# One stage over groups of five tiles for the finish of the attention sum, the moments and the gate of the second mixture

## The diff under test

`gat_finish`, the second mixture's `moments` and its `norm_dense` become one stage, `gat_front`. Per group of five tiles, VectorE divides, GpSimd adds the bias, ScalarE takes the exponential, VectorE combines min and max in one step into `tmp`, and GpSimd adds `tmp` to x; VectorE then does bn_stats and bn_aggr. The root is taken twice, for the first ten tiles and for the other fifteen. Normalizing moves to ScalarE, which for each tile also copies the transposed tile and the score. The bias row gets 1 added to it, the exponential a bias of -1, and the 1 of elu is subtracted from the row that `add_row` adds to x in an earlier stage.

```diff
@@ add_row
         pool.wait_ge(loaded, loads)
+        pool.tensor_scalar(row[:], row[:], -1.0, None, ALU.add).then_inc(added, 1)
+        pool.wait_ge(added, 1)
         pool.tensor_tensor(k.x[:], k.x[:], row[:].unsqueeze(1).to_broadcast([P, TILES, D]), ALU.add).then_inc(added, 1)
-        pool.wait_ge(added, 1)
+        pool.wait_ge(added, 2)
...
-def gat_finish(k, acc, tmp, bias):
+def gat_front(k, acc, tmp, bias, moe, xn_table):
...
+        part, count = TILES // RING, RING
+        groups = [slice(j * part, (j + 1) * part) for j in range(count)]
+        EARLY = 2
+        halves = [slice(0, EARLY * part), slice(EARLY * part, TILES)]
...
         @block.gpsimd
         def _(pool):
-            for piece in pieces:
-                pool.tensor_scalar(k.x[:, piece, :], k.x[:, piece, :], -1.0, None, ALU.add).then_inc(lowered, 1)
+            def add_bias(g):
+                pool.wait_ge(scaled, g + 1)
+                pool.tensor_tensor(heads(g), heads(g), b[:].unsqueeze(1).unsqueeze(1).to_broadcast(wide), ALU.add).then_inc(biased, 1)
+            def enter(g):
+                pool.wait_ge(raised, g + 1)
+                pool.tensor_tensor(k.x[:, groups[g], :], k.x[:, groups[g], :], tmp[:, groups[g], :], ALU.add).then_inc(entered, 1)
+            for g in range(count):
+                add_bias(g)
+            for g in range(count):
+                enter(g)
 
         @block.scalar
         def _(act):
-            for j, piece in enumerate(pieces):
-                act.wait_ge(biased, j + 1)
-                act.activation(tmp[:, piece, :], acc[:, piece, 0:D], ACT.Exp).then_inc(powered, 1)
+            def power(g):
+                act.wait_ge(biased, g + 1)
+                act.activation(tmp[:, groups[g], :], acc[:, groups[g], 0:D], ACT.Exp, bias=less[:]).then_inc(powered, 1)
+            def normalize(t):
+                if t >= RING:
+                    act.wait_ge(flipped, t - RING + 1)
+                    act.wait_ge(xn_stored[t % RING], 16 * (t // RING))
+                act.activation(xn[:, t % RING, :], k.x[:, t, :], ACT.Identity, bias=shift[:, t:t + 1],
+                               scale=k.rstd[:, t:t + 1]).then_inc(xn_ready, 1)
+            def turn(t):
+                act.wait_ge(flipped, t + 1)
+                if t >= 3:
+                    act.wait_ge(multiplied, t - 2)
+                act.copy(turned[:, t % 3, :], flips[t % 3]).then_inc(turned_back, 1)
+            def score(t):
+                act.wait_ge(multiplied, t + 1)
+                act.copy(moe.score[:, t, :], prods[t % 3]).then_inc(scored, 1)
...
+            for g in range(count):
+                power(g)
+            root(0)
+            act.wait_ge(normed, 1)
+            for t in range(TILES + 3):
+                if t == halves[1].start:
+                    root(1)
+                    act.wait_ge(normed, 2)
+                if t < TILES:
+                    normalize(t)
+                if 0 <= t - 1 < TILES:
+                    turn(t - 1)
+                if 0 <= t - 3 < TILES:
+                    score(t - 3)
+
+        @block.tensor
+        def _(pe):
...
+            for t in range(TILES + 1):
+                if t < TILES:
+                    flip(t)
+                if t >= 1:
+                    gate(t - 1)
 
         @block.vector
         def _(dve):
...
+            def raise_(g):
+                dve.wait_ge(powered, g + 1)
+                dve.scalar_tensor_tensor(tmp[:, groups[g], :], tmp[:, groups[g], :], 1.0, acc[:, groups[g], 0:D],
+                                         ALU.min, ALU.max).then_inc(raised, 1)
+            def spread(g):
+                tiles = range(groups[g].start, groups[g].stop)
+                dve.wait_ge(entered, g + 1)
...
+            for g in range(count):
+                scale(g)
+            for g in range(count):
+                raise_(g)
+            for g in range(count):
+                spread(g)
+                if g == EARLY - 1:
+                    vary(0)
+                if g == EARLY:
+                    settle(0)
+            vary(1)
+            settle(1)
...
-def mixture(k, moe, xn_table, y_table, func, softmax_first, result, add_norm, loads, out=None):
+def mixture(k, moe, xn_table, y_table, func, softmax_first, result, add_norm, loads, out=None, gated=False):
 
     nc = k.nc
-    moments(k, moe.name + "_ln", k.x, loads=loads[0:2])
-    norm_dense(k, moe.name + "_gate", moe.gate, moe.e, moe.score[:], xn_table=xn_table)
+    if not gated:
+        moments(k, moe.name + "_ln", k.x, loads=loads[0:2])
+        norm_dense(k, moe.name + "_gate", moe.gate, moe.e, moe.score[:], xn_table=xn_table)
```

More of the change, by code:

```diff
@@ L2128, in _, with heads @@
             run(dve, EG // G, Q, body)
-def gat_finish(k, acc, tmp, bias):
-    nc = k.nc
-    ctx, sem, sb = phase(k, "gat_finish")
+def gat_front(k, acc, tmp, bias, moe, xn_table):
+    nc, ps = k.nc, k.ps
+    ctx, sem, sb = phase(k, "gat_front")
     with ctx:
-        b, inv = sb("b", [P, HD]), sb("inv", [P, TILES, HEADS])
-        loaded, chain, biased, powered, lowered = (sem(n) for n in ("loaded", "chain", "biased", "powered", "lowered"))
+        b, inv, less = sb("b", [P, HD]), sb("inv", [P, TILES, HEADS]), sb("less", [P, 1])
+        stats, mv, shift = sb("stats", [P, TILES, 6]), sb("mv", [P, TILES, 2]), sb("shift", [P, TILES])
+        var = sb("var", [P, TILES])
+        xn, turned = sb("xn", [P, RING, D]), sb("turned", [P, 3, D])
+        loaded, chain, scaled, biased, powered, raised, entered, normed = (
+            sem(n) for n in ("loaded", "chain", "scaled", "biased", "powered", "raised", "entered", "normed"))
+        varied, rooted = sem("varied"), sem("rooted")
+        xn_ready, flipped, turned_back, multiplied, scored = (
+            sem(n) for n in ("xn_ready", "flipped", "turned_back", "multiplied", "scored"))
+        xn_stored = [sem(f"xn_stored{r}") for r in range(RING)]
+        part, count = TILES // RING, RING
+        groups = [slice(j * part, (j + 1) * part) for j in range(count)]
+        EARLY = 2
+        halves = [slice(0, EARLY * part), slice(EARLY * part, TILES)]
+        wide = [P, part, HEADS, HD]
+        flips, prods = [ps[:, j, 0:D] for j in range(3)], [ps[:, 3 + j, 0:moe.e] for j in range(3)]
         block = ctx.enter_context(nc.Block())
-        part = TILES // RING
-        pieces = [slice(j * part, (j + 1) * part) for j in range(RING)]
-        wide = [P, part, HEADS, HD]
+        def heads(g):
+            return acc[:, groups[g], 0:D].rearrange("p t (n d) -> p t n d", d=HD)
         @block.sync
@@ L2145, in _ @@
             sp.dma_start(b[:], bias.partition_broadcast(P)).then_inc(loaded, 16)
+            for t in range(TILES):
+                sp.wait_ge(xn_ready, t + 1)
+                sp.dma_start(xn_table[t * P:(t + 1) * P, :], xn[:, t % RING, :]).then_inc(xn_stored[t % RING], 16)
+            for r in range(RING):
+                sp.wait_ge(xn_stored[r], 16 * (TILES // RING))
         @block.gpsimd
         def _(pool):
-            for piece in pieces:
-                pool.tensor_scalar(k.x[:, piece, :], k.x[:, piece, :], -1.0, None, ALU.add).then_inc(lowered, 1)
+            def add_bias(g):
+                pool.wait_ge(scaled, g + 1)
+                pool.tensor_tensor(heads(g), heads(g), b[:].unsqueeze(1).unsqueeze(1).to_broadcast(wide), ALU.add).then_inc(biased, 1)
@@ new lines, in score, with root @@
+            def score(t):
+                act.wait_ge(multiplied, t + 1)
+                act.copy(moe.score[:, t, :], prods[t % 3]).then_inc(scored, 1)
+            def root(j):
+                act.wait_ge(varied, j + 1)
+                act.activation(var[:, halves[j]], var[:, halves[j]], ACT.Sqrt).then_inc(rooted, 1)
+            act.wait_ge(scaled, 1)
+            for g in range(count):
[12 more added lines that the diff above has]
+                    score(t - 3)
@@ new lines, in _, with flip, gate @@
+        @block.tensor
+        def _(pe):
+            def flip(t):
+                pe.wait_ge(xn_ready, t + 1)
+                if t >= 3:
+                    pe.wait_ge(turned_back, t - 2)
+                for half in range(2):
+                    last = pe.transpose(flips[t % 3][:, half * P:(half + 1) * P], xn[:, t % RING, half * P:(half + 1) * P], k.ident[:])
+                last.then_inc(flipped, 1)
+            def gate(t):
+                pe.wait_ge(turned_back, t + 1)
+                if t >= 3:
+                    pe.wait_ge(scored, t - 2)
+                for half in range(2):
+                    last = pe.matmul(prods[t % 3], turned[:, t % 3, half * P:(half + 1) * P], moe.gate[:, half, :],
+                                     start=(half == 0), stop=(half == 1))
+                last.then_inc(multiplied, 1)
+            pe.wait_ge(moe.small, SMALL_LOADS)
+            for t in range(TILES + 1):
[3 more added lines that the diff above has]
+                    gate(t - 1)
@@ L2160, in _, with scale, vary, settle @@
```

(33 more changed lines are left out.)

## What the kernel has to compute

```python
# third block: attention sum, bias, elu, residual
w = e / jnp.maximum(rowsum, EPS)[src]
heads = [segment_sum(w[:, hd:hd + 1] * x[dst], src, num_segments=N) for hd in range(H)]
out = jax.nn.elu(jnp.stack(heads, axis=1) + b)
x = x + out.reshape(N, H * 64)

# fourth block: layer norm, gate, experts
m, v = mean(x), var(x)
xn = (x - m) / jnp.sqrt(v + eps)
logits = xn @ gate_w + gate_b
probs = jax.nn.softmax(logits)
...
```

## Baseline

| what | us |
| --- | --- |
| time, median of three runs | 2808.64 |
| the profiled execution, its time / its span | 2807.49 / 2805.6 |
| `gat_finish`: its first VectorE step begins | 2381.25 |
| the bias row is there, the first division begins | 2384.08 |
| the last step of `gat_finish` begins (1.49 long) | 2423.57 |
| `moments`: 25 bn_stats, from 2426.30 | 8.27 |
| 25 bn_aggr, from 2434.60 | 1.76 |
| `norm_dense`: the first tile is normalized from | 2438.43 |
| two later tiles begin to be normalized at | 2454.77 and 2455.94 |
| the last score is copied out (0.17 long) from | 2469.03 |
| the 25 bn_stats of an earlier stage, beside a GpSimd addition, from 1756.03 | 8.26 |

### Its profile

One profiled execution on the slowest core, in us unless ns is written; L12 is line 12 of the kernel. 1 busy time (PEld: TensorE's weight loads), 2 busy tenths in 40 slices (PEclk: granted clock), 3 DMA queues, 4 the chain that ended last, 5 costly groups with the idle time before them and its releaser, 6 DMA issues. The chain is left out here.

```text
span 2805.6 us, 48549 instructions
## 1 busy us (share of the span) xinstructions
PE 2241.3 (80%) x13987; PEld 1707.9 (61%) x13988; DVE 1672.1 (60%) x5058; ACT 755.6 (27%) x2091; POOL 1233.7 (44%) x1235
## 2 busy tenths in 40 slices
PE   5899888668998999899529998268787877239996
PEld 2222333237887888788529994156666666238993
DVE  7999999963332323222574435757777777873335
ACT  0399677322111111000223323121111110232331
POOL 0267000005761772575025551157777775215550
PEclk7699999879999999999559996578888887559996
DMA  3000122142433433332432223041111111002224
GB/s 76 1 1 1 69 90 94 45 125 83 121 94 101 126 95 108 108 102 53 167 133 71 72 69 110 6 150 30 29 30 30 30 29 21 32 15 66 67 69 148
DMA packets 230516, 201.24 MB, mean 72 GB/s; under 512 B 57899, under 2 KB 203391, under 8 KB 230361
## 3 DMA queue, kind: packets, MB, share of 16 engines
q1 hardware_dynamic: 158664, 131.01, 14.9%
q0 software_dynamic: 38816, 48.30, 6.7%
q10 hardware_dynamic: 32880, 19.99, 2.3%
HBM read 136.81 MB, written 61.88 MB: 71 GB/s over the span
## 5 line engine op out<-in xcount | busy, mean ns | idle before, releaser
L1207 PE MATMUL ps<-big 128*128 128x256 bf16 (+1 forms) x5625 | 637.9, 274 | 17.8 <-DMA big<-convs_held 17.8
L1207 PEld LDWEIGHTS ps<-big 128*128 128x128 f16 x5625 | 551.8, 98 | 93.0 <-DMA big<-convs_held 18.6
L2025 POOL DMA_INDIRECT gat_sum_msg<-gat_table,gat_sum_idx x416 | 393.1, 945 | 198.0 <-issue 124.9
L1159 POOL DMA_INDIRECT order_packed<-edges,order_at x416 | 397.7, 956 | 141.7 <-issue 137.0
L2059 PE MATMUL ps<-big,gat_sum_hot 128*128 128x260 f32 x832 | 261.5, 470 | 90.3 <-DVE big L2115 90.3
L2059 PEld LDWEIGHTS ps<-big,gat_sum_hot 128*128 128x128 f32 x832 | 179.4, 232 | 153.2 <-DVE big L2115 125.3
L847 PE MATMUL ps<-big 128*128 128x400 f16 x992 | 211.6, 339 | 35.4 <-DVE big L817 23.0
L1768 PEld LDWEIGHTS ps<-moe_experts_x_t,moe_experts_w 128*128 128x128 f32 x1920 | 228.4, 195 | 4.9 <-issue 1.9
L1768 PE MATMUL ps<-moe_experts_x_t,moe_experts_w 128*128 128x128 f32 x1920 | 229.0, 279 | 1.1 <-DVE moe_experts_x_t L1720 1.1
L1779 PE MATMUL ps<-big,moe_experts_hid_t 128*128 x960 | 217.8, 380 | 3.4 <-ACT moe_experts_hid_t L1706 3.3
L2115 DVE TENSOR_TENSOR big<-big,ps 128x260 f32 x416 | 176.8, 425 | 64.8 <-issue 30.4
(11 more groups left out here) (392 smaller groups left out, 3359.3 us busy)
## 6 DMA issues: line engine op xcount, KB each, us to landing
big<-counts SPq DMA_DIRECT2D x120, 480.0 KB, 5.4
counts<-big SPq DMA_DIRECT2D x100, 200.0 KB, 1.9
big<-in_L_ffn_w SPq DMA_DIRECT2D x8, 2048.0 KB, 13.4
pieces<-big ACTq DMA_DIRECT2D x75, 192.0 KB
big<-in_L_ffn_W SPq DMA_DIRECT2D x4, 2048.0 KB, 16.8
big<-y_table SPq DMA_DIRECT2D x28, 256.0 KB, 7.5
order_packed<-edges,order_at POOLq DMA_INDIRECT x416
gat_sum_msg<-gat_table,gat_sum_idx POOLq DMA_INDIRECT x416, 2.4
```

The source lines that it names most:

```text
L1159: pool.indirect_dma_start(out=slots.packed[:, c:c + 1], out_offset=None, in_=edges[:, :], in_offset=bass.IndirectOffsetOnAxis(ap=slots.at[ ...
L1207: last = pe.matmul(sums[u % 2][:, 0:width], adj[:, jj % 2, w, i * P:(i + 1) * P], part[:, n % 2, q, w, 0:width], start=(w == 0 and q == 0) ...
L2025: pool.indirect_dma_start(out=msg[:, g, c, :], out_offset=None, in_=table[:, :], in_offset=bass.IndirectOffsetOnAxis(ap=idx[:, g, c:c + 1] ...
```

## Forecast, written ahead of the run

Nothing later overlaps the stretch from 2381.2 to 2469.2 us, so its losses are the kernel's. The new stage and ScalarE-bound loop end 7.4 us earlier, the lowered row costs 0.8: net 6.6, 2802.0 us, range 2793 to 2808.

## Timing with the edit

Run time stayed within half a per cent, down by 0.24%.

The changed kernel takes 2801.84 us (median of 18 runs, 2800.19 to 2806.70) against 2808.77 us for the kernel before (18 runs). The ratio is 0.9976, 95% interval 0.9969 to 0.9983: faster by 6.9 us, between 4.8 and 8.7.

What follows compares the result with a forecast made beforehand.

Steps and rivals of the forecast that it cites:

- VectorE and GpSimd don't overlap in these steps: Raising steps of the new stage: ten VectorE holds of 1.49 plus eight GpSimd holds of 2.73, 36.7 us, ending at 2421.0.
- The first normalized tile ten microseconds earlier: Start of the tile loop: three groups' moments and the roots bring the first normalized tile to about 2428.5, from 2438.43.
- ScalarE as the limit of the tile loop, at 1.24 us a tile: Tile loop: limit moves from TensorE's 1.17 to ScalarE's normalizing, turning and score copy, 1.14 us, about 1.24 with gaps.
- the tail, put at 2.3 us: After the 25 tiles of 1.24 us: 2.3 us more, so that the loop ends at 2461.8.
- The feared lockstep at 1.7 us a tile: Tile loop: ScalarE and TensorE wait on each other, eating 12 us more, kernel near 2814; chance of slower 0.06.
- The lowered row costs 0.8 us: Earlier addition upstream: the row lowered ahead of it holds up the copy by some 0.8 us.

## Looking back

### Why the prediction was right, and where it was not

The prediction was 2802.0 us, range 2793 to 2808, faster being likelier than not; the kernel takes 2801.84 against 2808.77, a ratio of 0.9976 (0.9969 to 0.9983). That 6.9 us came out so near the 6.6 forecast is in part luck: the stage saved more than forecast, and a cost was not foreseen.

**The main cause.** From the first step of the finish to the expert choice the kernel needs 79.4 us and not 88.5, 9.1 less, and what follows takes as long as before (335.9 and 335.8 us). Two runs split the 9.1. Leaving out the lowering of x on GpSimd, alone, took this stretch from 88.5 to 77.5: -11.0. Joining the stages as well, with all twenty wide steps on VectorE, took it to 70.7: another -6.8. Of these, 2.0 are the wide steps, which follow each other more closely (28.0 us and not 30.0); normalizing after two groups' moments and not after all five is worth 3.6, as tried in the changed kernel; the rest was not taken apart. Handing ten of those steps to GpSimd, as the change does, brought it back up to 79.4: +8.7. So the kernel is faster because a GpSimd pass that held up VectorE is gone and because the stages overlap, in spite of the work moved to GpSimd. With the additions kept on VectorE the kernel took 2793.64 us, a ratio of 0.9945.

**VectorE and GpSimd don't overlap in these steps: right.** The prediction added both engines' times: ten VectorE steps of 1.49 and eight GpSimd additions of 2.73, 36.7 us. Measured: 35.5. A raising step (min and max in one, over 1280 columns) took 4.16 us beside the GpSimd additions and 1.49 without them. The Trainium skill, "SBUF — State Buffer", section "Who interferes with whom", says that a VectorE instruction with two SBUF inputs contends with a GpSimd instruction that reads SBUF, and that one with a single input outside the two-port modes doesn't. The traces agree for the raising steps, which have two inputs, and for bn_stats, which has one: 25 of them took 8.26 us beside a GpSimd addition and 8.27 without one. But the step on ten variances, with one input, took 1.20 us beside an addition and 0.17 without; whether it ran in a two-port mode, no run here shows.

**The first normalized tile ten microseconds earlier: right.** Forecast 47.3 us after the stage's start, measured 47.0 (57.2 before). Two misses cancel in it: the stretch up to the first bn_stats took 35.5 us and not 36.7, and from there to the first tile it was 8.3 and not 7.5, as the step on the first ten variances waited for GpSimd. The two roots (one for the first ten tiles, one for the rest) matter for it: with all moments ahead of the first tile the stage took 83.0 us, 3.6 more, and the kernel 2806.76 us, a ratio of 0.9991.

**ScalarE as the limit of the tile loop, at 1.24 us a tile: wrong.** The loop's step stayed at 1.17 us. TensorE was busy for 15.00 of 15 us in the loop, at the lower clock level, while ScalarE, with 0.61 + 0.37 + 0.17 = 1.15 of work, waited 0.23 for it in each step. The forecast put gaps between ScalarE's three operations; in the trace their records overlap instead and fill 0.94 us. The loop and its tail took 31.1 us where 33.3 were forecast: of these 2.2 us, 1.75 are the step, and the rest the tail, put at 2.3 us, which no row showed; it took 1.8. So the last score came 9.9 us earlier and not 7.4. Of that 9.1 are left at the expert choice, because the barrier that stood between the finish and the moments now stands behind the last score (1.37 us from there to the choice, 0.55 before). The feared lockstep at 1.7 us a tile did not come.

**The lowered row costs 0.8 us: too small, by a term left out.** The change subtracts elu's 1 from a row that GpSimd adds to x in an earlier stage, and a copy on VectorE waits for that addition; it waits 1.0 us longer. But with the added GpSimd instruction the 416 later gathers of the attention sum also take 952 ns each in the median and not 944, and from the first gather to the stage it is 2.8 us longer. With the row step alone in the kernel before (adding 0.0), the kernel took 2812.05 us, a ratio of 1.0015; with the row step on VectorE in the changed kernel, the gathers were back at 944 ns and the kernel took 2799.54 us (ratio 0.9968; its interval overlaps that of the change, so it is the gathers that show it).

The sum: -9.1 + 1.0 + 2.8 = -5.3 us from single traces; measured -6.9, between -8.7 and -4.8.

### What to carry to other kernels

Before handing steps to a second engine, look whether either engine's steps get longer while both run: here a 1.49 us step became 4.16, and the ten steps that were moved made the stretch 8.7 us longer. When a change does several things, price each part by itself; here one deleted pass saved 11.0 us of the stretch, more than the 9.1 of the whole change. In a tile loop, compare the busy times per tile of each engine: here the engine that took over work (1.15 us) stayed under the one that sets the step (1.17 us), so the move cost the rate nothing, but gave it nothing either.

### What the runs showed of the hardware that was not expected

- One more small GpSimd instruction, some 85 us ahead of the first gather of the attention sum, took the median of the 416 gathers from 944 to 952 ns, or to 955 with that step alone in the kernel before; three such steps left it at 944. Gathers that run over 400 us ahead of the instruction differ too, by 1 to 3 ns in the median. Why is open.
- Twenty VectorE steps over 1280 columns started every 1.40 us where no step waited for the one just ahead (five in 7.10 us), and were 1.53 us apart where each waited for its predecessor, though a single one takes 1.49 in both.
